# The last attention of a four-layer model: outputs written transposed from a stationary v, and a part of the copies moved from VectorE to ScalarE

## The diff under test

In the last attention, v becomes the stationary side: it is kept as 32 columns a head, 16 of them zero, and the turned probabilities (82 or 83 queries) are moved. Four heads stand on four groups of 32 output partitions, a head of the second four is added into the other 16 rows of the same group, and `po` comes out transposed. The transposition of the outputs and its copy are gone; instead the inverse sums are widened to 256 columns by GpSimd (`rx`), turned by a matmul with the identity, copied (`bc`), and multiplied with `po` straight into `oT`. The copies of the turned probabilities of the first 83 queries go from VectorE to ScalarE, `pT` has three buffers, and the output products run one step later. v is copied in two parts, and the inverses are taken in two. In `gates`, GpSimd's products are made by VectorE in one instruction a chunk.

```diff
-    AT = (dict(ckv=0, qr=1, kr=2, k0=3, o1=4, k1=4, q0=5, q1=6, rs=7, v0=8, v1=9, o0=10) if causal else
+    AT = (dict(ckv=0, qr=1, kr=2, k0=3, o1=3, k1=4, q0=5, q1=6, rs=7, v0=8, v1=9, o0=9) if causal else
...
-        v = [r.sb(f"v{s}", [Q0, 2, D]) for s in range(2)]
+        v = [r.sb(f"v{s}", [Q0, 2, H // 2, 2, 32]) for s in range(2)]
...
-        pT = r.sb("pT", [Q0, 2, 3, 2, 84])
-        o = r.sb("o", [Q0, 2, D])
+        rc = r.sb("rc", [Q0, 2, H])
+        rx = r.sb("rx", [Q0, 2, D])
+        pT = r.sb("pT", [Q0, 3, 3, 2, 84])
+        bc = r.sb("bc", [P, KD, 84])
...
-                def turn_outputs(p, b, what):
+                def spread_inverses(p, b, what):
...
-                    pe.wait_ge(o_ready, 2 * b + q + 3)
+                    pe.wait_ge(rx_ready, 2 * b + q + 1)
...
-                        last = nc.tensor.transpose(bank[:, k * 84:k * 84 + m], o[0:m, q, k * P:(k + 1) * P], core.ident[0:m, 0:m])
+                        last = nc.tensor.matmul(bank[:, k * 84:k * 84 + m],
+                                                rx[0:m, q, k * P:(k + 1) * P],
+                                                core.ident[0:m, 0:m], start=True, stop=True)
...
                 def outputs(b, s, i):
...
-                    for h in range(n):
-                        f0 = (k * HPT + h0 + h) * HD
-                        for kt in KTS[q]:
-                            w = QT[kt][1]
-                            last = nc.tensor.matmul(po[0:m, f0:f0 + HD], pT[0:w, i % 2, h, kt, 0:m],
-                                                    v[s][0:w, kt, f0:f0 + HD], start=(kt == 0), stop=(kt == KTS[q][-1]))
+                    for kt in KTS[q]:
+                        w = QT[kt][1]
+                        for h in range(n):
+                            x, j = (h0 + h) // PAIRS, (h0 + h) % PAIRS
+                            last = nc.tensor.matmul(po[32 * j:32 * j + 32, k * N + t0:k * N + t0 + m],
+                                                    v[s][0:w, kt, k * PAIRS + j, x, :], pT[0:w, i % 3, h, kt, 0:m],
+                                                    start=(x == 0 and kt == 0), stop=(x == 1 and kt == KTS[q][-1]))
...
                         late(p, before, s, i, turn, 2)
-                        late(p, before, s, i, outputs, 3)
+                        late(p, before, s, i, outputs, 4)
...
+                def widen(b, q):
+                    m = QT[q][1]
+                    pool.wait_ge(r_done, 2 * b + q + 1)
+                    each = rc[0:m, q, :].unsqueeze(2).to_broadcast([m, H, HD])
+                    none = core.zeros[0:m, :].rearrange("p (h d) -> p h d", d=HD)
+                    nc.gpsimd.tensor_tensor(rx[0:m, q, :].rearrange("p (h d) -> p h d", d=HD), each, none, ALU.add).then_inc(rx_ready, 1)
...
             @block.scalar
             def _(act):
+                def turned(b, i):
+                    n = GROUPS[STEPS[i][1]][2]
+                    act.wait_ge(t_done, NS * b + i + 3)
+                    src = pt[i % 2][0:Q0, 0:n * 168].rearrange("p (h k m) -> p h k m", h=n, k=2)
+                    nc.scalar.activation(pT[0:Q0, i % 3, 0:n, 0, 0:Q0], src[:, :, 0, 0:Q0], ACT.Copy).then_inc(early_read, 1)
...
                         last.then_inc(p_done, 1)
-
+                        if 1 <= i <= NG:
+                            turned(b, i - 1)
...
-                        nc.vector.tensor_copy(v[s][0:m, j, :], bank[0:m, 0:D]).then_inc(pj_read, 1)
+                        for x in range(2):
+                            last = nc.vector.tensor_copy(v[s][0:m, j, :, x, x * HD:(x + 1) * HD],
+                                                         bank[0:m, x * P:(x + 1) * P].rearrange("p (e d) -> p e d", d=HD))
+                        last.then_inc(pj_read, 1)
...
+                def normalize(b, q):
+                    t0, m = QT[q]
+                    dve.wait_ge(o_done, 2 * b + q + 1)
+                    nc.vector.tensor_tensor(oT[:, :, ds(b * N + t0, m)],
+                                            po[:, 0:2 * N].rearrange("p (k n) -> p k n", k=2)[:, :, t0:t0 + m],
+                                            bc[:, :, 0:m], ALU.mult).then_inc(o_ready, 1)
...
                 def turned(b, s, i):
                     q, g = STEPS[i]
+                    if q == 0:
+                        return
...
-            if not grouped:
-                @block.gpsimd
-                def _(pool):
-                    for c in range(2 * NT // CHUNK):
-                        js = slice(c * CHUNK, (c + 1) * CHUNK)
-                        pool.wait_ge(hot_ready, c + 1)
-                        for x, what in enumerate((idv, gw)):
-                            each = what[:, :, :].rearrange("p k t -> p (k t)")[:, js].unsqueeze(2).to_broadcast([TT, CHUNK, NBLK])
-                            last = nc.gpsimd.tensor_tensor(values[:, js, x, :], hot[:, js, :], each, ALU.mult)
-                        last.then_inc(values_ready, 1)
...
+                def products(c):
+                    js = slice(c * CHUNK, (c + 1) * CHUNK)
+                    wide2 = [TT, CHUNK, 2, NBLK]
+                    dve.wait_ge(hot_ready, c + 1)
+                    V.tensor_tensor(values[:, js, :, :], hot[:, js, :].unsqueeze(2).to_broadcast(wide2),
+                                    vals[:, :, :, :].rearrange("p k t x -> p (k t) x")[:, js, :].unsqueeze(3).to_broadcast(wide2),
+                                    ALU.mult).then_inc(values_ready, 1)
...
                 for c in range(2 * NT // CHUNK):
                     hots(c)
                     insides(c)
+                    products(c)
```

More of the change, by code:

```diff
@@ L1500, in causal_attention @@
     GROUPS = [(k, h0, n) for k in range(KD) for h0, n in ((0, 3), (3, 3), (6, 2))]
+    PAIRS = 4
     NG = len(GROUPS)
@@ L1643, in turn @@
                     pe.wait_ge(p_done, NS * b + i + 4)
-                    pe.wait_ge(t_read, NS * b + i + 1)
+                    if 2 <= i < NG + 2:
+                        pe.wait_ge(early_read, NG * b + i - 1)
+                    else:
+                        pe.wait_ge(t_read, NG * b + (i + 1 if i < 2 else i - NG + 1))
                     for h in range(GROUPS[g][2]):
@@ L1657, in outputs @@
                         pe.wait_ge(o_ready, 2 * b + q + 2)
-                    pe.wait_ge(t_read, NS * b + i + 3)
-                    for h in range(n):
-                        f0 = (k * HPT + h0 + h) * HD
-                        for kt in KTS[q]:
-                            w = QT[kt][1]
-                            last = nc.tensor.matmul(po[0:m, f0:f0 + HD], pT[0:w, i % 2, h, kt, 0:m],
-                                                    v[s][0:w, kt, f0:f0 + HD], start=(kt == 0), stop=(kt == KTS[q][-1]))
+                    if q == 0:
+                        pe.wait_ge(early_read, NG * b + i + 1)
+                    else:
+                        pe.wait_ge(t_read, NG * b + i - NG + 3)
+                    for kt in KTS[q]:
[5 more added lines that the diff above has]
+                                                    start=(x == 0 and kt == 0), stop=(x == 1 and kt == KTS[q][-1]))
                     if g == NG - 1:
@@ L1684, in period @@
                             if what[0] == "o":
-                                turn_outputs(p, before if what == "o1" else p, what)
+                                spread_inverses(p, before if what == "o1" else p, what)
                             else:
@@ L1693, in _ @@
                 each_period(pe, period)
[L1694 to L1697, removed]
+                outputs(B - 1, 1, NS - 4)
+                for i in (NS - 2, NS - 1):
+                    turn(B - 1, 1, i)
+                    outputs(B - 1, 1, i - 1)
                 outputs(B - 1, 1, NS - 1)
-                turn_outputs(B, B - 1, "o1")
+                spread_inverses(B, B - 1, "o1")
             @block.gpsimd
@@ L1715, in _ @@
                 keys(0, 1, 1)
+                widen(0, 0)
                 with pool.Fori(0, B // 2 - 1) as i:
                     for s in range(2):
+                        widen(2 * i + s, 1)
                         keys(2 * i + (s + 1), 2 * i + (s + 2), s)
+                        widen(2 * i + (s + 1), 0)
+                widen(B - 2, 1)
+                widen(B - 1, 0)
+                widen(B - 1, 1)
             @block.scalar
             def _(act):
+                def turned(b, i):
[3 more added lines that the diff above has]
+                    nc.scalar.activation(pT[0:Q0, i % 3, 0:n, 0, 0:Q0], src[:, :, 0, 0:Q0], ACT.Copy).then_inc(early_read, 1)
                 def sequence(b):
@@ L1787, in projected, with inverses_spread @@
                         rotated(bank, P, dst[s][:, j, :], at, qk_ready, 4 * b + JOBS.index(what) + 1)
-                def outputs_turned(p, b, what):
+                def inverses_spread(p, b, what):
                     q = int(what[1])
-                    t0, m = QT[q]
+                    m = QT[q][1]
                     at, bank = take(p, what)
```

(42 more changed lines are left out.)

13 lines of the change are left out of this document (6 added, 7 removed).

## What the kernel has to compute

```python
def _L3_attn_ref(x, W_kv_down, W_k_up, W_v_up, W_q, W_q_rope, W_k_rope, W_o):   # x: [16, 165, 256], 16 heads of 16
    c_kv = x @ W_kv_down
    k_rope = _rotary_apply(c_kv @ W_k_rope, cos, sin)
    k = (c_kv @ W_k_up).reshape(Bb, Tt, NH, HD)
    v = (c_kv @ W_v_up).reshape(Bb, Tt, NH, HD)
    q = (x @ W_q).reshape(Bb, Tt, NH, HD)
    q_rope = _rotary_apply(x @ W_q_rope, cos, sin)
    scores = jnp.einsum('bqhd,bkhd->bhqk', q, k) + jnp.einsum('bqr,bkr->bqk', q_rope, k_rope)[:, None]
    scores = jnp.where(causal, -jnp.inf, scores / math.sqrt(HD + D_R))
    w = jax.nn.softmax(scores, axis=-1)
    attn = jnp.einsum('bhqk,bkhd->bqhd', w, v).reshape(Bb, Tt, D_MODEL)
    return attn @ W_o

# each expert layer: softmax router over 8 experts, the two largest taken,
# the tokens sorted into blocks of 128 by expert (layer 3 with a capacity), then expert MLPs on the blocks
```

## Where the time went without the edit

| | |
|---|---|
| median of 3 runs | 2853.21 us (2846.37 to 2864.25) |
| profiled execution, its own time | 2863.76 us |
| its span | 2861.9 us |
| busy over the span | PE 2537.5 us (89%), VectorE 1391.1 (49%), ScalarE 957.0 (33%), GpSimd 618.9 (22%) |
| last attention | about 2212 to 2620 us from the start of the span |
| routing step behind it | about 2664 to 2705 us |

### Profiler output for the unedited kernel

The page is one execution under the profiler, slowest core; times in us unless marked ns, Lnnn a source line. Parts: engine busy times, 40 slices in busy tenths (PEclk is TensorE's granted clock), DMA queues, the critical chain, the costliest instruction groups (busy, mean ns, idle before and its releaser), DMA issues. The chain is left out here.

```text
span 2861.9 us, 55601 instructions
## 1 busy us (share of the span) xinstructions
PE 2537.5 (89%) x17656; PEld 2061.0 (72%) x17657; DVE 1391.1 (49%) x3664; ACT 957.0 (33%) x2979; POOL 618.9 (22%) x570
## 2 busy tenths in 40 slices
PE   5899999789999499998799888699995999999597
PEld 3566667679999266666788557699993777777596
DVE  5566564511111566663566631311114888887411
ACT  2311211133444133331222334144442666564142
POOL 2000002323333133220000320333331111111332
PEclk9999999789999699996899869699997999999598
DMA  5000001453222200000100030333222000001552
GB/s 141 6 0 0 0 0 28 145 150 67 35 37 30 58 2 2 2 2 1 45 0 0 4 96 31 111 97 96 36 34 60 1 0 0 0 0 38 171 154 60
DMA packets 86041, 124.47 MB, mean 43 GB/s; under 512 B 15384, under 2 KB 70806, under 8 KB 85886
## 3 DMA queue, kind: packets, MB, share of 16 engines
q1 hardware_dynamic: 62654, 93.60, 10.6%
q0 software_dynamic: 22640, 29.17, 6.1%
q10 hardware_dynamic: 640, 0.30, 0.1%
HBM read 94.23 MB, written 33.60 MB: 45 GB/s over the span
## 5 line engine op out<-in xcount | busy, mean ns | idle before, releaser
L2389 ACT ACTIVATE ffn_hid<-ffn_ph,ffn_b 128x128 f32<-128x128 f32 x872 | 320.5, 368 | 492.0 <-PE ffn_ph L2369 432.3
L2369 PEld LDWEIGHTS ffn_ph<-ffn_xbT,moe_w 128*128 128x128 f32 x3488 | 411.4, 194 | 11.0 <-issue 5.5
L2369 PE MATMUL ffn_ph<-ffn_xbT,moe_w 128*128 128x128 f32 x3488 | 412.3, 277 | 4.3 <-DVE ffn_xbT L2402 2.7
L2376 PE MATMUL ffn_py<-moe_w,ffn_hid 128*128 128x256 f32 x1744 | 394.5, 379 | 0.0
L2376 PEld LDWEIGHTS ffn_py<-moe_w,ffn_hid 128*128 128x128 f32 x1744 | 322.9, 190 | 39.4
L2338 POOL DMA_INDIRECT hd_dram<-ffn_yb,ffn_put x109 | 173.2, 1589 | 337.9 <-DVE ffn_yb L2414 337.9
L1734 ACT ACTIVATE attn_pr<-attn_sc,attn_nb 82x165 f32<-82x165 f32 (+1 forms) x512 | 198.7, 389 | 23.0 <-PE attn_pt L1648 16.7
L2410 DVE TENSOR_TENSOR ffn_ya<-ffn_py,moe_b 128x256 f32<-128x256 f32 x109 | 46.3, 424 | 329.4 <-PE ffn_py L2376 329.4
L2402 DVE COPY ffn_xbT<-ffn_pt 128x256 f32<-128x256 f32 x112 | 47.5, 424 | 319.4 <-PE ffn_pt L2360 317.4
L2329 POOL DMA_INDIRECT ffn_xb<-xnd_dram,ffn_take x115 | 119.6, 1040 | 230.2 <-DVE ffn_take L2403 191.2
L1348 ACT ACTIVATE attn_pT<-attn_pt 82x660 f32<-82x660 f32 (+1 forms) x128 | 91.8, 717 | 198.4 <-PE attn_pt L1234 198.4
(11 more groups left out here) (313 smaller groups left out, 4345.2 us busy)
## 6 DMA issues: line engine op xcount, KB each, us to landing
moe_w<-in_W_dram SPq DMA_DIRECT2D x48, 1024.0 KB, 7.6
hd_dram<-h SPq DMA_DIRECT2D x6, 720.0 KB, 4.8
xnd_dram<-layer_xn SPq DMA_DIRECT2D x6, 720.0 KB, 6.7
hd_dram<-h SPq DMA_DIRECT2D x6, 600.0 KB, 4.1
xnd_dram<-layer_xn SPq DMA_DIRECT2D x6, 600.0 KB, 4.1
moe_b<-in_b_dram SPq DMA_DIRECT2D x24, 128.0 KB, 8.3
h<-hd_dram SPq DMA_DIRECT2D x4, 720.0 KB, 7.3
out_dram<-hd_dram SPq DMA_DIRECT2D x1, 2640.0 KB, 10.3
```

The source lines that it names most:

```text
L2369: last = nc.tensor.matmul(ph[m % 4][:, 0:SB], w1[s][:, k, m * P:(m + 1) * P], xbT[:, k, :], start=(k == 0), stop=(k == KD - 1))
L2376: last = nc.tensor.matmul(py[:, 0:D], hid[:, m, :], w2[s][:, m, :], start=(m == 0), stop=(m == KF - 1))
L2389: nc.scalar.activation(hid[:, m, :], ph[m % 4][:, 0:SB], func, bias=b1[:, ds((WS * i + s) * KF + m, 1)]).then_inc(h_ready, 1)
```

## Measured

The kernel needs nearly the same time, 0.41% less.

The changed kernel took 2853.23 us, the median of 20 runs, beside 2862.16 us for the kernel before, also of 20. The ratio is 0.9959, with a 95% interval of 0.9945 to 0.9974: 12 us faster, where the forecast was 49.

A forecast was written before the change was run, and what follows sets the result against it. The last attention was taken as bound by TensorE, with VectorE close behind. From 2853 us, 48 less there and 4 less in routing gave 2801, put at 2804 us for some loss at the attention's start and end; range 2778 to 2836 us.

The forecast's parts named there:

- The sum: Last attention: TensorE and VectorE, at 20 to 21 us, wait for each other; 22.5 us a sequence, 3.0 us less.
- The step on the products: Last attention, TensorE: 96 output product records a sequence fall from 82 to 45 ns each, 3.5 us less.
- The step on the hand-overs: Last attention, TensorE: no term for passages between full-width and 32-column work; the new form's rate was estimated from layer 1.
- The step on the inverses: Last attention, TensorE: turned inverses take two records where a transposition took one, about 0.3 us more a sequence.
- The step on who is the limit: Last attention: TensorE bounds a sequence, VectorE close behind; they come to about 21.0 and 20.4 us, ScalarE to 17.7.
- The step on the routing: Routing: VectorE alone makes the first chunk in 3.5 us, not 5.0; 1.5 us less in each of three, 4 in all.
- The way to the other side: Last attention: short products no faster, ScalarE's copies and GpSimd's inverses add waits, 1 us a sequence: 2868 us; slower 0.06.

## Afterwards

### Why the prediction was wrong

The prediction said that the attention would fall by 3.0 us a sequence, 48 us in sixteen, and the routing by 4 us, to 2804 us. It counted from 2853 us. The kernel took 2853.23 us beside 2862.16 us for the kernel before, each over twenty runs, 12 us less by the ratio (0.9959, 0.9945 to 0.9974). A sequence fell from 25.93 to 25.26 us, and the attention by 8.2 us, without a fall of the clock in the run before that cost 1.7 us more.

**The main cause.** TensorE's output products did become 2.49 us a sequence shorter, 6.61 to 4.12 us, and 1.83 us of that went back into other parts of TensorE's own sequence: 1.14 us into starts delayed at the passages between full-width and 32-column work, 0.43 us into turning the inverses, 0.26 us into a longer wait for VectorE's copy of the next x. The 1.14 are the 1.00 us that the transpositions grew by and the 0.14 us of the scores. The passages have a price of their own. In a kernel whose products have 128 stationary columns, with the same copies, six transpositions took 0.43 us up to the next burst, as before the change, and not 0.53, and 4.25 us a sequence instead of 5.30. And the delay isn't a wait for the copies, since in the changed kernel each copy had ended 2.4 us or more before the products that read it. The Trainium skill, TensorEngine Tiling (Array Packing), Key Properties, says that changing the tiling mode drains TensorE. The trace agrees with that: the products begin about 0.1 us later behind full-width work, and their first weight load no longer begins 0.07 us ahead of them; the scores behind them take 0.06 us longer than behind 128-column products, of which the kernel before paid some 0.04; twelve times a sequence.

**The sum.** Of the forecast 3.0 us a sequence 0.67 came. The missing 2.33 are 1.0 for a misread old rate of the products, 1.14 for the passages, 0.13 for the inverses and 0.26 for the wait for x, less the 0.2 that the prediction had taken off its own 3.2 for engines that wait for each other.

**The step on the products: the size of the saving was misread.** The prediction took 0.99 us for twelve records of the old form, 82 ns each, and 45 ns as the new rate, 3.5 us less a sequence. The new rate was right: 4.12 us for 96 records is 43 ns. The old one was 69 ns, 6.61 us for 96. The 0.99 us is the length of a burst up to the modelled end of its last matmul, but the next scores had begun 0.84 us after the burst's start. The Trainium skill, Perfetto Trace Analysis, Tensor Engine Instruction (MATMUL, LD_WEIGHTS), says that the end time of a matmul is estimated by the profiler and the start is not; the trace agrees, for the next burst starts 0.15 us ahead of this end. This took 1.0 us off the forecast of 3.5.

**The step on the hand-overs: left out.** The prediction set the duration of the new form, seen in layer 1 in long bursts of 32 records, against bursts of 4 to 12 that stand alone between full-width operations. The price of each passage wasn't in the sum. With the products of two steps put together, six bursts a sequence and not twelve, transpositions and products together took 7.66 us instead of 9.42. Of the 1.76 us 0.42 are a wait that went; the rest is about 0.09 us for each of six passages and 0.14 us for each burst that is saved. That kernel's sequences took 24.15 to 24.62 us where the clock stayed up, not 25.26, so the time came back in part as longer waits for VectorE (1.5 to 1.7 us for x, not 1.0), and in five of fourteen sequences a fall of the clock took 1.7 us more.

**The step on the inverses: mis-sized.** The prediction had 0.3 us more a sequence for two records in place of one. It was 0.43 us in these bursts.

**The step on who is the limit: TensorE was, but not alone.** The prediction read 24.16, 22.05 and 15.46 us of a sequence for TensorE, VectorE and ScalarE, took TensorE as the limit and added VectorE's relief. Its terms for the others came out well: a whole sequence has VectorE at 22.31 us before and 20.93 after, 1.4 us less where 1.6 were forecast, and ScalarE at 15.89 and 17.39. TensorE went from 24.60 to 23.75 us, not to 21.0. What it left out is that TensorE waits for VectorE at fixed places, and where VectorE is relieved matters. Cut a sequence into two stretches: from its second step to the end of its eighth (steps 1 to 7), and from its ninth to the end of the next sequence's first (steps 8 to 0). VectorE was busy 11.78 of 14.56 us in the first and 10.54 of 11.37 us in the second, and the copies were taken from it in the first. Steps 1 to 7 went from 14.56 to 13.84 us, steps 8 to 0 from 11.37 to 11.40. That isn't the relief alone: a wait of the first products of a half of the queries, until VectorE has taken the outputs of the half before out of `po`, 0.47 us before and 0.42 after, moved from the first stretch to the second, and without it both became 0.3 us shorter. In steps 8 to 0 the products saved 1.52 us (3.31 to 1.79), and all of it went: 0.4 us to that wait, 0.6 to passages, 0.3 to the inverses, 0.26 to the wait for x.

Two runs show what VectorE's load costs in each stretch. With the copies of the first 83 queries put back on VectorE steps 1 to 7 grew by 0.40 us and steps 8 to 0 didn't change. With three of the six pairs of copies for the last 82 queries moved to ScalarE too, steps 8 to 0 fell from 11.46 to 11.04 us, the wait for x from 1.01 to 0.65, and steps 1 to 7 didn't change. The Trainium skill, TensorEngine Tiling (Array Packing), PSUM Bottleneck, says that tiling speeds up TensorE but not the emptying of PSUM, and advises both ScalarE and VectorE for it; the runs agree, with 0.42 us a sequence for the copies of the first queries and as much for half of the others.

**Even less work for TensorE would have brought little.** With 0.87 us of products a sequence left out, the sequence fell by 0.27 us; where the three pairs of late copies were on ScalarE already, by 0.37. What came in the place was a longer wait for x, and a wait of up to 0.4 us for the inverses, which since the change pass through GpSimd. So waits among the engines take back over half of what TensorE saves, and VectorE's load explains only a part of it. How much of the rest is the order of VectorE's instructions (the copy of x stands behind the last copy of the probabilities) wasn't tried.

**The step on the routing: right, each a little smaller.** The prediction had 1.5 us less in each of three routing steps, and put three times that down as 4 us in all. TensorE's first product came 3.66 us after the first `hot`, not 4.98, so 1.3 us less three times, 4.0 us, and its own 19.07 us ran on as said.

**The way to the other side** that the prediction named was that short products run no faster, with ScalarE's copies and the inverses putting in new waits. The first half of it didn't happen (69 to 43 ns). The second did in part: 0.13 us a sequence more around the projection of k, ahead of the inverses, and 0.26 us more of the wait for x. New costs of over 1 us a sequence did come into TensorE's order, as that way had it, but as passages and not as waits for ScalarE or GpSimd.

### What to carry to other kernels

Take the price of a form from the distance between the starts of neighbouring bursts, at both of its ends, and not from the length of a burst: here it read 82 ns where 69 were paid. A packed form whose bursts stand alone between full-width work pays for entry and exit each time: 0.15 us beside full-width products and 0.1 us more than the kernel before paid, for a burst that saved 0.42 us at most and nothing at four records; it is worth most in few, long bursts. And read the busy shares and the waits stretch by stretch before counting a relief: a copy taken from an engine helped the stretch in which it stood and not the other. When two kernels are compared by stretches, look first whether a wait has moved across the cut.

### What the runs showed of the hardware

- A passage from full-width to 32-column matmuls delayed TensorE by 0.09 to 0.10 us, and the scores behind it by about 0.06 us, beside a kernel with 128-column products. The passage cost the same at every number of records. Bursts of twelve and eight records (two sets of keys) took 0.42 and 0.41 us, of six and four (one set) 0.27, and 24 records (four sets) 0.70. So heads side by side on different groups of output partitions were nearly free, each further set of keys cost 0.14 to 0.15 us, and a burst had a fixed part of about 0.14 us beside its passages.
- A product record with 128 stationary and 82 moved columns took 112 ns, with 82 stationary and 16 moved 70 ns, with 32 stationary and 82 moved (three groups side by side) 35 ns.
- In the kernel with half the bursts the granted clock fell to 1.2 GHz in five of fourteen sequences, each time behind the wait for x at the head of a sequence (1.72 us in the one shown), and each fall cost some 1.7 us. In the changed kernel, which waits 1.01 us there, it stayed at 2.4 GHz through these sequences. But nine of the fourteen had no fall behind such a wait (1.5 to 1.7 us), and the kernel before had one, in its tenth sequence, 11 us behind a wait of 0.78 us, so the wait alone doesn't decide it.
- VectorE's `hot` took 0.75 us while GpSimd was idle and 1.66 us beside GpSimd's products before the change, and 0.74 us each time after it. The Trainium skill, GPSIMD Engine Reference, Specifications, says that GpSimd shares its SBUF interfaces with VectorE, with contention for VectorE's instructions with two SBUF inputs; the trace agrees for these. Not every such instruction was slowed, though. The later `inside` took 2.54 us, 0.92 us more, as `hot` did, but the first one began 0.17 us before GpSimd's first product, ran beside it, and took its 1.62 us as after the change; that product of GpSimd took 2.43 us, the next one 1.61. The slower instructions cost TensorE nothing behind its first product, since its own 19.07 us ran on without a wait, before and after.
